# Local and sliding attention: SyncE issues a pair's stack loads ahead of the shift transfer

## The chip, the core and the metric

The kernel runs on one core of a Trainium2 chip. The core has TensorE (PE, matmuls), VectorE (DVE), ScalarE (ACT), GpSimd (POOL) and SyncE (SP), which here only issues transfers. Each engine runs its own list of instructions in order and waits for the others on semaphores; transfers are issued on the queue of an engine and carried out by 16 DMA engines. The metric is the time on the device in microseconds of one launch.

## What is computed

Eight blocks follow each other on 2048 tokens of width 128, each as x + block(layernorm(x)). The change touches two of them, both windowed attention with 16 heads of width 8: the local one (window 128, with biases and a feed-forward part) and the sliding one (window 64). Their core, shortened:

```python
q, k, v = (proj(Wq), proj(Wk), proj(Wv))
scores = jnp.einsum('bhnqd,bhnwkd->bhnqwk', qb, kg) * scale
scores = jnp.where(valid[None, None], scores, -1000000000.0)
p = jax.nn.softmax(scores.reshape(B, Hn, nb, BS, nw1 * BS), axis=-1)
out = jnp.einsum('bhnqwk,bhnwkd->bhnqd', p, vg)
```

## The kernel before, in words

`window_heads_stage` runs one attention layer by itself. It takes the 16 heads in 8 pairs (PAIRS). The two heads of a pair, g = 0 and 1, lie in the two halves of the partitions.

For each head, q and k in three bf16 parts (48 rows of 2048 tokens) lie in DRAM in `image_dram`. They are loaded to SBUF as `q_stack` and `k_stack`, with room for three pairs (STACKS = 3, pair h in buffer h % 3). A pair takes four loads of 192 KB (`load_half`, L1285).

PE computes the scores twice. First `max_units` (L1214), 8 units w = 0 to 7 a pair: DVE takes each row's maximum under the mask (L1373). The negated maxima are the shift. GpSimd splits them into three bf16 parts (L1406 to L1412), PE turns them into rows (`shift_rows`, L1224), ScalarE copies them out to `pair_rows` (L1341), and two transfers of 12 KB (`store_shift`, L1291) write them as rows 48 to 50 of the `q_stack` of each half: SyncE sends g = 0, GpSimd g = 1. Then `exp_unit` computes the scores again with these rows as three more rows of the contraction, 8 units u = 0 to 7 a pair: matmuls that add the mask (L1245), then the scores (L1253), and ScalarE takes the exponential (L1357). `pv_step` multiplies with V (L1275), 4 steps a pair.

The order on PE is written out: the max units of pair h run between the score units of the pairs before. Score unit u of pair e is due at LAG + u = 5 + u steps after the pair's first max unit, so units 0 to 2 of pair e run with the last three max units of pair e + 1, and units 3 to 7 with the first five of pair e + 2. In the first score unit of a pair PE waits for both halves of its shift (`shift_loaded`), ahead of the mask matmuls. At the first max unit of pair h PE waits for its four stack loads (`stack_loaded`). The rows of pair e + 1's shift are turned and copied at unit 5 of pair e (SHIFT_UNIT).

SyncE's order is the body that the change edits. `load_stacks(h)` waits, from the fourth pair on, until all 8 score units of pair h - 3 are done (`st_ready`), since these read the buffer to be loaded, and then issues the four loads. For e = 1 to 5 it loads pair e + 2, so it waits for the last score unit of pair e - 1. `rows_taken.after(e + 1)` is ScalarE's copy of pair e's shift rows.

Of the kernel before, what the change touches and what calls it, by code (L numbers as in the profile page):

```python
# [53 lines left out]
STACKS = 3  # L54
# [3 lines left out]
PAIRS = HEADS // 2  # L58
# [1061 lines left out]
def fetch_pair_outputs(c, sp, out_stored, out_taken, sums_loaded, sums_inverted, inverse_stored, fetched, last_stored):  # L1120

    for p in range(2):
        sp.wait_ge(*out_stored[p].after(len(range(p, PAIRS - 1, 2)) * 16))
    sp.dma_start(c.sums[0:EARLY * CHUNKS, :], c.pair_out[:, 0:EARLY, HD, :]).then_inc(sums_loaded.sem, 16)
    for k in range(CHUNKS):
        sp.dma_start(c.big[0:EARLY * HD, 0, k * CHUNK:(k + 1) * CHUNK], c.pair_out[k, 0:EARLY, 0:HD, :]).then_inc(fetched.sem, 16)
    sp.wait_ge(*sums_inverted.after(1))
    sp.dma_start(c.inverse_dram[0:EARLY].rearrange("h (k q) -> k h q", k=CHUNKS), c.sums[0:EARLY * CHUNKS, :])\
        .then_inc(inverse_stored.sem, 16)
    sp.wait_ge(*inverse_stored.after(16))  # L1130
    fetch_inverse(c, sp, 0, EARLY).then_inc(fetched.sem, 16)
    sp.wait_ge(*out_taken.after(PAIRS))
    sp.dma_start(pair_rows_out(c, PAIRS - 1), c.out_head[:, (PAIRS - 1) % 2, :]).then_inc(last_stored.sem, 16)
    sp.wait_ge(*last_stored.after(16))


def window_heads_stage(c, window, biases):
# [142 lines left out]
    def load_half(engine, h, g):  # L1280

        b = h % STACKS
        head = 2 * h + g
        for n, stack in enumerate((c.q_stack, c.k_stack)):
            engine.dma_start(rows_of(stack, b, g, ROWS, slice(0, N_TOK)), c.image_dram[n, :, head * HD:(head + 1) * HD, :])\  # L1285
                .then_inc(stack_loaded[b].sem, 16)

    def store_shift(engine, e, g):

        dst = rows_of(c.q_stack, e % STACKS, g, EXP_ROWS, slice(0, N_TOK))[ROWS:EXP_ROWS]  # L1290
        engine.dma_start(dst.rearrange("s (t n) -> s t n", n=P), c.pair_rows[g * PARTS * TILES:(g + 1) * PARTS * TILES, :])\  # L1291
            .then_inc(shift_loaded[g].sem, 16)

    with nc.Block() as block:

        @block.tensor
        def _(pe):
            scored = [0] * PAIRS
            weighed = [0] * PAIRS

            def catch_up(e, at):

                while weighed[e] < TPC and pv_due(weighed[e]) <= at:
                    pv_step(pe, e, weighed[e])
                    weighed[e] += 1
                while scored[e] < EXP_UNITS and exp_due(scored[e]) <= at:
                    exp_unit(pe, e, scored[e])
                    scored[e] += 1

            for h in range(PAIRS):  # L1310
                for w in range(STEP):
                    max_units(pe, h, w)
                    if h == 1 and w == 2:
                        shift_rows(pe, 0)
                        pe.wait_ge(*rows_taken.after(1))
                    if h > 1:
                        catch_up(h - 2, STEP + w)
                    if h:
                        catch_up(h - 1, w)
            for at in range(STEP, 2 * STEP):  # L1320
                catch_up(PAIRS - 2, at)
                catch_up(PAIRS - 1, at - STEP)
            for at in range(STEP, 2 * STEP):
                catch_up(PAIRS - 1, at)
# [103 lines left out]
        @block.sync  # L1428
        def _(sp):
            def load_stacks(h):  # L1430

                if h >= STACKS:
                    sp.wait_ge(*st_ready.after((h - STACKS + 1) * EXP_UNITS))
                for g in range(2):
                    load_half(sp, h, g)

            load_half(sp, 0, 0)
            for h in range(1, STACKS):
                load_stacks(h)
            for e in range(PAIRS):  # L1440
                sp.wait_ge(*rows_taken.after(e + 1))
                store_shift(sp, e, 0)
                if 1 <= e < PAIRS - STACKS + 1:
                    load_stacks(e + STACKS - 1)
            fetch_pair_outputs(c, sp, out_stored, out_taken, sums_loaded, sums_inverted, inverse_stored, fetched, last_stored)

    fetched.passed((CHUNKS + 1) * 16)
# [656 lines left out]
```

## Time and profile before

| | us |
|---|---|
| median of 3 runs | 3106.58 |
| lowest and highest | 3104.66, 3110.2 |
| the profiled execution | 3112.47 |
| its span | 3110.7 |
| PE busy in the span | 2581.2 (83%) |
| DVE busy | 2227.3 (72%) |
| ScalarE busy | 1511.3 (49%) |
| local attention's pairs | about 420 to 580 |
| sliding attention's pairs | about 980 to 1130 |

The span is what the profiler records between the first and the last instruction; the time of the execution is 1.8 us more. An engine is called busy while it works on an instruction, and its share over the whole span mixes stages with different limits, so the two attention layers are read by themselves. "Granted clock" is the share of full speed at which TensorE was allowed to run. Lines are those of the kernel before; a row of the timeline gives start, duration, engine, line, operation, tiles and count, and in brackets the idle time ahead of it and who ended that.

### The profile page before, as it was taken

The numbers are of one execution on the slowest core, as the hardware profiler recorded it, in microseconds if no ns is written. First come the engines' busy times: TensorE is split into PE (matmuls) and PEld (weight loads), VectorE is DVE, ScalarE is ACT, GpSimd is POOL, SyncE is SP. The second block draws the span as 40 slices with busy tenths as digits, with TensorE's granted clock in tenths as the row PEclk, the third lists the DMA queues.
The fourth block names the chain that finished last, engine by engine and source line by source line (L and its number), as shares of the span: only waits on it lengthen the run. The fifth ranks groups of instructions, "written<-read, shape, count | busy, mean of one in ns | idle before, by whom it ended". The sixth has DMA issues, their size and how long they took to land. (4 is left out here: it accounts for less than half of the span.)

```text
span 3110.7 us, 48178 instructions
## 1 busy us (share of the span) xinstructions
PE 2581.2 (83%) x17750; PEld 1275.2 (41%) x17750; DVE 2227.3 (72%) x5296; ACT 1511.3 (49%) x1891; POOL 362.6 (12%) x654
## 2 busy tenths in 40 slices
PE   6699747479994644999999996995699999999699
PEld 3588624358882431111111112884111111111488
DVE  6644576244446627999999993556799999996554
ACT  2222224232222421477777775321077777778322
POOL 4100221020002102000000001003000000000100
PEclk8799868779996875799999997996599999999799
DMA  2000031100003123000000001000300000001000
GB/s 53 22 22 21 0 123 57 45 15 22 16 12 112 58 56 112 15 26 23 25 28 28 29 19 48 16 20 2 112 15 29 28 29 29 29 29 35 18 25 25
DMA packets 71160, 110.95 MB, mean 36 GB/s; under 512 B 16471, under 2 KB 41949, under 8 KB 70445
## 3 DMA queue, kind: packets, MB, share of 16 engines
q1 hardware_dynamic: 62460, 93.99, 9.3%
q0 software_dynamic: 7744, 12.19, 1.3%
q8 instruction: 123, 2.02, 0.3%
q10 hardware_dynamic: 752, 2.10, 0.2%
q14 instruction: 81, 0.66, 0.1%
HBM read 66.84 MB, written 39.32 MB: 34 GB/s over the span
## 5 line engine op out<-in xcount | busy, mean ns | idle before, releaser
L1040 DVE TENSOR_REDUCE pair_mx<-ps 128x1 f32<-128x512 f32 x2048 | 1268.6, 683 | 39.8 <-PE ps L911 38.5
L1027 ACT ACTIVATE prob<-ps 128x1024 f32<-128x1024 f32 x1024 | 990.0, 1021 | 231.5 <-PE ps L937 229.9
L911 PE MATMUL ps<-k_stack,q_stack 48*128 48x512 bf16 x2048 | 643.8, 405 | 95.3 <-DMA k_stack<-image_dram 51.7
L951 PE MATMUL ps<-prob,v_head 128*32 128x512 f32 x4096 | 547.2, 606 | 1.3 <-ACT prob L1027 1.0
L911 PEld LDWEIGHTS ps<-k_stack,q_stack 48*128 48x128 bf16 x2048 | 148.6, 93 | 954.6 <-DVE pair_mx L1040 881.1
L1761 DVE TENSOR_TENSOR hid<-silu,ps 128x512 f32<-128x512 f32 x360 | 246.2, 686 | 370.5 <-PE ps L1698 251.0
L1730 ACT ACTIVATE silu<-ps 128x512 f32<-128x512 f32 x360 | 214.7, 598 | 575.1 <-PE ps L1698 567.0
L937 PE MATMUL ps<-q_stack,k_stack 51*128 51x512 bf16 x2048 | 439.9, 383 | 8.1 <-ACT prob L1027 4.7
L1710 PEld LDWEIGHTS ps<-wd,hid 128*128 128x128 f32 (+1 forms) x2880 | 364.3, 191 | 27.3 <-issue 2.6
L1710 PE MATMUL ps<-wd,hid 128*128 128x128 f32 (+1 forms) x2880 | 368.8, 275 | 0.4
L1698 PE MATMUL ps<-ht_part,wg_part 128*128 128x512 f32 (+1 forms) x1080 | 336.2, 420 | 16.1 <-PEq L300 14.8
L1698 PE MATMUL ps<-ht_part,wu_part 128*128 128x512 f32 (+1 forms) x1080 | 311.3, 397 | 2.5 <-DVE hid L1761 2.5
L1373 DVE CUSTOM_DVE_ANT_0 ps<-ps,mask 128x256 f32<-128x256 f32 (+2 forms) x512 | 180.1, 420 | 104.4 <-PE ps L1214 102.2
L1698 PEld LDWEIGHTS ps<-ht_part,wu_part 128*128 128x128 f32 (+1 forms) x1080 | 200.2, 186 | 57.6 <-DVE hid L1761 5.2
L1698 PEld LDWEIGHTS ps<-ht_part,wg_part 128*128 128x128 f32 (+1 forms) x1080 | 182.5, 188 | 43.7 <-issue 15.1
L1745 DVE SCALAR_TENSOR_TENSOR x<-ps,cw_now,x 128x128 f32<-128x128 f32 x544 | 152.9, 343 | 54.7 <-PE ps L1710 37.3
L1357 ACT ACTIVATE prob<-ps 128x1024 f32<-128x1024 f32 (+1 forms) x128 | 113.9, 917 | 133.1 <-PE ps L1253 132.8
L1214 PE MATMUL ps<-k_stack,q_stack 48*128 48x256 bf16 (+2 forms) x512 | 55.4, 303 | 137.4 <-DMA k_stack<-image_dram 104.4
L951 PEld LDWEIGHTS ps<-prob,v_head 128*32 128x32 f32 x4096 | 80.7, 108 | 120.1 <-issue 117.3
L937 PEld LDWEIGHTS ps<-q_stack,k_stack 51*128 51x128 bf16 x2048 | 103.6, 94 | 62.7 <-ACT prob L1027 45.8
L1069 POOL CAST shift<-rowmax 128x16 bf16<-128x16 f32 x32 | 6.3, 198 | 959.5 <-DVE rowmax L1044 959.5
L1629 POOL TENSOR_TENSOR wg_part<-wg,wg_part 128x352 fp32r<-128x352 f32 (+1 forms) x36 | 30.2, 839 | 681.9 <-ACT wg_part L1622 681.9
(181 smaller groups left out, 1769.1 us busy)
## 6 DMA issues: line engine op xcount, KB each, us to landing
q_stack<-image_dram SPq DMA_DIRECT2D x92, 192.0 KB
k_stack<-image_dram SPq DMA_DIRECT2D x92, 192.0 KB
image_dram<-parts SPq DMA_DIRECT2D x16, 768.0 KB, 4.3
out_dram<-out_head POOLq DMA_DIRECT2D x44, 256.0 KB, 4.8
image_dram<-parts SPq DMA_DIRECT2D x16, 512.0 KB, 5.2
image_dram<-parts SPq DMA_DIRECT2D x16, 256.0 KB, 5.2
qk<-out_dram SPq DMA_DIRECT2D x16, 224.0 KB
qk<-inverse_dram SPq DMA_DIRECT2D x4, 896.0 KB
```

Of the source, the lines that this page charges most:

```text
L911: nc.tensor.matmul(bank(c, MAX_BANKS[unit % len(MAX_BANKS)]), rows_of(c.q_stack, b, g, ROWS, slice(t * P, (t + 1) * P)), rows_of(c.k_stack ...
L937: ins = nc.tensor.matmul(bank(c, 2 * (u % 2) + g), rows_of(c.k_stack, b, g, EXP_ROWS, slice(kb * P, (kb + 1) * P)), rows_of(c.q_stack, b, ...
L951: ins = nc.tensor.matmul(out, c.v_head[:, e % 2, kb, :], unit, start=(kb == 0), stop=(kb == TILES - 1), skip_group_check=True)
L1027: nc.scalar.activation(c.prob[:, u % P_UNITS, :], c.ps[:, 2 * (u % 2) * CHUNK:2 * (u % 2) * CHUNK + UNIT], ACT.Exp, scale=scale).then_inc( ...
L1040: nc.vector.reduce_max(mx[:, w:w + 1], bank(c, MAX_BANKS[unit % len(MAX_BANKS)]), AX.X).then_inc(max_taken.sem, 1)
L1357: nc.scalar.activation(probs, scores, ACT.Exp, scale=scale).then_inc(exp_done.sem, 1)
L1373: ins = nc.vector.tensor_tensor_reduce(scores, scores, c.mask32[:, window, P - back:WIDE], 1.0, LOWEST, ALU.add, ALU.max, accum_out=mx[:, ...
L1698: ins = nc.tensor.matmul(bank(c, at + unit % 2)[0:m], w[:, p, u, j * P:j * P + m], c.ht_part[:, v, k * CHUNK:(k + 1) * CHUNK], start=(a == ...
L1710: ins = nc.tensor.matmul(bank(c, 4 + k % 2)[:, t * P:(t + 1) * P], c.hid[0:m, k % 2, j, t * P:(t + 1) * P], c.wd[0:m, p, j, :], start=(j = ...
L1730: nc.scalar.activation(c.silu[0:m, unit % 2, :], bank(c, unit % 2)[0:m], ACT.Silu).then_inc(silu_ready.sem, 1)
L1745: ins = nc.vector.scalar_tensor_tensor(tile, out, c.cw_now[:, p, k * TPC + t:k * TPC + t + 1], tile, ALU.mult, ALU.add)
L1761: nc.vector.tensor_tensor(c.hid[0:m, k % 2, j, :], c.silu[0:m, unit % 2, :], bank(c, 2 + unit % 2)[0:m], ALU.mult).then_inc(hid_ready.sem, 1)
```

## The change

In SyncE's loop over the pairs, the four stack loads, with the wait that precedes them, are now issued ahead of the wait for the shift rows and the shift's own transfer, for e = 1 to 5. Nothing else differs.

```diff
             for e in range(PAIRS):
+                if 1 <= e < PAIRS - STACKS + 1:
+                    load_stacks(e + STACKS - 1)
                 sp.wait_ge(*rows_taken.after(e + 1))
                 store_shift(sp, e, 0)
-                if 1 <= e < PAIRS - STACKS + 1:
-                    load_stacks(e + STACKS - 1)
             fetch_pair_outputs(c, sp, out_stored, out_taken, sums_loaded, sums_inverted, inverse_stored, fetched, last_stored)
```

SyncE before, in the local layer, from the loads of the third pair to those of the fifth. A row is one or more equal instructions; the brackets name the semaphores waited for (`full_shift_rows_taken` is `rows_taken`, `full_scores_ready` is `st_ready`):

```order
114 L1291 DMA q_stack_3<-pair_rows_3 3x16x128 [waits full_shift_rows_taken] x2
115 L1285 DMA q_stack_3<-image_dram 48x1x2048 [waits full_scores_ready]
116 L1285 DMA k_stack_3<-image_dram 48x1x2048
117 L1285 DMA q_stack_3<-image_dram 48x1x2048
118 L1285 DMA k_stack_3<-image_dram 48x1x2048
119 L1291 DMA q_stack_3<-pair_rows_3 3x16x128 [waits full_shift_rows_taken]
120 L1285 DMA q_stack_3<-image_dram 48x1x2048 [waits full_scores_ready]
```

The same place on SyncE in the changed kernel:

```order
114 L1291 DMA q_stack_3<-pair_rows_3 3x16x128 [waits full_shift_rows_taken]
115 L1285 DMA q_stack_3<-image_dram 48x1x2048 [waits full_scores_ready]
116 L1285 DMA k_stack_3<-image_dram 48x1x2048
117 L1285 DMA q_stack_3<-image_dram 48x1x2048
118 L1285 DMA k_stack_3<-image_dram 48x1x2048
119 L1291 DMA q_stack_3<-pair_rows_3 3x16x128 [waits full_shift_rows_taken]
120 L1285 DMA q_stack_3<-image_dram 48x1x2048 [waits full_scores_ready]
```

Two shift transfers stood ahead of the first four loads, and now only pair 0's does; pair 1's stands behind the four, and each later shift moves behind a group of four likewise.

PE, whose order is the same in both kernels, where pair 1's first score unit and pair 3's first max unit stand. `full_max_scores_taken` and `full_exp_done` are DVE's and ScalarE's semaphores, `full_shift_loaded_0` and `_1` those of the shift's two halves, `full_stack_loaded_0` that of the stack loads of buffer 0:

```order
476 L1245 MATMUL ps<-half_k,half_ident 128x512 [waits full_exp_done]
477 L1245 MATMUL ps<-half_k,half_ident 128x512 x3
478 L1253 MATMUL ps<-q_stack,k_stack 128x256 x2
479 L1253 MATMUL ps<-q_stack,k_stack 128x128 x2
480 L1214 MATMUL ps<-k_stack,q_stack 128x256 [waits full_max_scores_taken]
481 L1214 MATMUL ps<-k_stack,q_stack 128x256 x3
482 L1245 MATMUL ps<-half_k,half_ident 128x512 [waits full_exp_done,full_shift_loaded_1,full_shift_loaded_0]
```

```order
495 L1245 MATMUL ps<-half_k,half_ident 128x512 x3
496 L1253 MATMUL ps<-q_stack,k_stack 128x256 x4
497 L1214 MATMUL ps<-k_stack,q_stack 128x128 [waits full_max_scores_taken,full_stack_loaded_0]
498 L1214 MATMUL ps<-k_stack,q_stack 128x128
499 L1214 MATMUL ps<-k_stack,q_stack 128x256 x2
```

Nothing moved here. The last score unit of pair 0 (rows 476 to 479) raises the semaphore on which SyncE's loads wait; one max unit behind it stands the wait for the shift, and fifteen rows further the wait for the stack.

## Rows read from the trace of the kernel before

**Rows 1.** Busy time by stretch: PE, PEld, DVE, ACT, POOL; clock, DMA share, GB/s

```profile
420.00:580.00 160.00, 111.63 (x1703) 62.47 (x1704) 102.11 (x520) 67.96 (x79) 30.03 (x63) 0.82 0.16 50
980.00:1130.00 150.00, 92.56 (x1768) 60.13 (x1768) 85.79 (x520) 56.89 (x81) 21.00 (x61) 0.79 0.19 58
```

**Rows 2.** Waits of PE, 450:560, then 1005:1125: us in total, times, longest

```profile
PE ps L1214 <- DMA k_stack<-image_dram: 22.6, 5, 5.1
...
PE ps L1214 <- DMA k_stack<-image_dram: 27.8, 5, 6.2
```

**Rows 3.** Waits of SyncE's queue in the same two windows, same columns

```profile
SPq L1285 <- PE ps L1253: 14.8, 5, 3.0
...
SPq L1285 <- PE ps L1253: 13.7, 5, 2.9
```

**Rows 4.** Timeline of SyncE, one round of the local layer: start, us, instruction

```profile
474.31 0.78 SPq L1291 DMA_DIRECT2D q_stack<-pair_rows  x1
478.06 0.75 SPq L1285 DMA_DIRECT2D q_stack<-image_dram  x1
...
480.36 0.70 SPq L1285 DMA_DIRECT2D k_stack<-image_dram  x1
```

**Rows 5.** Timeline of PE and GpSimd in that round; idle time before in brackets

```profile
477.86 0.38 PE L1214 MATMUL ps<-k_stack,q_stack 48*128 48x256 bf16 x4
478.08 0.59 PE L1245 MATMUL ps<-half_k,half_ident 64*128 64x512 bf16 x4
...
481.20 0.38 PE L1214 MATMUL ps<-k_stack,q_stack 48*128 48x256 bf16 x4
...
484.82 0.24 POOL L1412 TENSOR_TENSOR pair_shift<-pair_rowmax,pair_shift 128x32 bf16<-128x32 f32 x1
...
486.80 0.50 PE L1214 MATMUL ps<-k_stack,q_stack 48*128 48x128 bf16 x4 [4.56 <-DMA k_stack<-image_dram]
...
493.58 0.26 PE L1224 MATMUL ps<-ident,pair_shift 128*96 128x128 bf16 x1
```

**Rows 6.** Transfers issued at 474:478: KB, median us from issue to landing

```profile
q_stack<-pair_rows POOLq DMA_DIRECT2D x1, 12.0 KB, 2.2
```

**Rows 7.** Timeline of SyncE: first load of the first and last rounds, each layer

```profile
458.52 0.78 SPq L1285 DMA_DIRECT2D q_stack<-image_dram  x1
...
536.80 0.74 SPq L1285 DMA_DIRECT2D q_stack<-image_dram  x1
...
1015.78 0.77 SPq L1285 DMA_DIRECT2D q_stack<-image_dram  x1
...
1087.62 0.73 SPq L1285 DMA_DIRECT2D q_stack<-image_dram  x1
```

**Rows 8.** Timeline of PE: the restarts that belong to them, of five each

```profile
467.23 0.50 PE L1214 MATMUL ps<-k_stack,q_stack 48*128 48x128 bf16 x4 [4.52 <-DMA k_stack<-image_dram]
...
545.23 0.50 PE L1214 MATMUL ps<-k_stack,q_stack 48*128 48x128 bf16 x4 [4.25 <-DMA k_stack<-image_dram]
...
1024.54 0.45 PE L1214 MATMUL ps<-k_stack,q_stack 48*128 48x128 bf16 x4 [5.40 <-DMA k_stack<-image_dram]
...
1096.40 0.45 PE L1214 MATMUL ps<-k_stack,q_stack 48*128 48x128 bf16 x4 [5.42 <-DMA k_stack<-image_dram]
```

**Rows 9.** Timeline of SyncE at the start, then issues at 0:60 with landing

```profile
7.66 0.36 SPq L172 DMA_DIRECT2D w_in<-in_L_attn_a_W_in_T_dram  x1
8.07 0.43 SPq L172 DMA_DIRECT2D conv_w<-in_L_attn_a_conv_w_dram  x1
...
w_in<-in_L_attn_a_W_in_T_dram SPq DMA_DIRECT2D x1, 256.0 KB, 2.6
...
conv_w<-in_L_attn_a_conv_w_dram SPq DMA_DIRECT2D x1, 4.0 KB, 2.4
```

**Rows 10.** Busy time by stretch as in rows 1: the stall and behind it

```profile
482.20:486.80 4.60, 0.04 (x2) 0.01 (x2) 1.24 (x7) 1.64 (x3) 1.62 (x5) 0.87 0.42 133
486.80:492.20 5.40, 5.40 (x58) 3.11 (x60) 2.56 (x15) 1.02 (x1) 0.00 (x0) 0.50 0.09 32
```

## The prediction

> **What bounds the kernel now.** The windows by stage come first. The change touches only the two windowed attention layers; they lie at 420 to 580 us and 980 to 1130 us of a span of 3110.7 us, and in them TensorE (PE) is busy 111.63 of 160 us and 92.56 of 150 us, DVE 102.11 and 85.79 [rows 1]. Neither engine is full, so something else sets the pace. The table of waits names it: in these layers the first matmul of a pair's max scores (L1214) makes PE wait for the stack loads, five times in each layer, 22.6 us in the first and 27.8 us in the second [rows 2]. The reader is to see that this is the only PE wait there that is long, and that it comes once a pair.
>
> Next, why the loads are late. The table of waits of SyncE's queue says that its first stack load (L1285) waits for PE's score matmuls L1253, five times a layer, 14.8 and 13.7 us in all, up to 3.0 us each [rows 3]. The timeline of SyncE shows one round: shift transfer issued at 474.31, the four loads at 478.06 to 481.06 (480.36 + 0.70) [rows 4]. Issuing the shift took 0.78 us, and SyncE then stood idle until 478.06. So the shift does not hold the loads back; the semaphore of the last score unit does.
>
> The timeline of PE on the same round tells what is between the issue and the stall: max scores for w = 5 at 477.86, then at 478.08 the mask matmuls that open the next pair's first score unit, and at 486.80 the max scores that had waited 4.56 us for the stack [rows 5]. That unit at 478.08 is the one that needs the shift rows of both halves.
>
> **What the change does to this, step by step.**
>
> Removed: nothing. Added: nothing. Five shift issues a layer move behind four stack issues, and with them behind the wait for the last score unit of the pair before. SyncE is the only queue whose order changes.
>
> Step 1, the loads. They start when the last score unit is done, as before. Gain: 0 us, since SyncE was idle ahead of each of them [rows 3, 4]. No reason in these rows lets them start sooner: the semaphore rises with PE, and the queue is empty then.
>
> Step 2, the issue of the shift. It could go when ScalarE has written the rows (474.31). Now it goes behind the fourth load, at 481.1, which is 3.0 us after the first load's issue and 6.8 us later than now. What is queued behind SyncE's wait: the shift itself only. Who waits for the shift: PE at 478.08. GpSimd sends the other half of the shift on its own queue as before, and PE needs both.
>
> Step 3, the landing. A shift alone lands 2.2 us after its issue (GpSimd's half [rows 6]). Behind four loads it is not alone. From the first load's issue to the PE's restart, 458.52 to 467.23 is 8.71 us, 536.80 to 545.23 is 8.43, and the mean of the five of the first layer is 8.70; in the second layer 1015.78 to 1024.54 is 8.76, 1087.62 to 1096.40 is 8.78, the mean of five 8.92 [rows 7, 8]. Two bounds for the time from first load issue to usable shift. Lower: 3.0 + 2.2 = 5.2 us, if the shift passes the loads. Upper: the loads' own end plus a whole load's turn; four loads fill 8.7 us less about 2.2 of latency, so 1.6 us each, hence 8.8 + 1.6 = 10.4 us. The nearest row for a small transfer behind a big one is at the start of the kernel: w_in (256 KB) issued at 7.66 lands after 2.6 us, at 10.3; conv_w (4 KB) issued at 8.07 lands after 2.4 us, at 10.5 [rows 9]. The small one does not pass and comes 0.2 us later. I take 0.4 us behind the stack: the shift has 12 KB and its issue is itself 0.7 us behind the last load's. So 9.1 us in the first layer and 9.3 in the second.
>
> Step 4, what PE loses. Today the 8.70 us hold about 4.2 us of PE's work (the end of one round: three score units, two max units, one product with V) and 22.6 / 5 = 4.5 us of idle. With the shift late, PE stops at 478.1 instead, and does that work behind the landing; when it comes to the next pair's stack, that has long landed, and the old stall is gone. One stall is replaced by a longer one, and the loss of a round is its length less the old one:
> first layer, 5 x (8.70 + 0.4) - 22.6 = 22.9 us;
> second layer, 5 x (8.92 + 0.4) - 27.8 = 18.8 us.
> Sum 41.7 us. In both layers the unit that needs the shift stands one max unit behind the score unit that releases the loads, so the same formula holds in the second. What had hidden the loads was the work behind the shift; now that cover is gone.
>
> Step 5, the clock. In the round shown the granted clock is 0.87 on average in the stall, since it falls in its course, and 0.50 in the 5.40 us after PE restarts [rows 10]; that is the lower of its two levels, 1.2 GHz against 2.4. The new stall still ends in a restart at half clock, but at another place of the round. I take as many microseconds at half clock as before, so 0; the slow stretch now covers the three score units instead of the first max units, both of PE's own work. If it lasted twice as long, another 5.4 us at half clock would hold only 2.7 us of full-clock work: up to 2.7 us a round lost, 27 us in all.
>
> Step 6, what comes late after that. The maxima of the pair end later, so GpSimd's split of the next shift does too, and the matmul L1224 needs it. Today the last max unit of a pair runs at 481.20, GpSimd's last split step ends at 485.06, 3.9 us behind it, and L1224 comes at 493.58 [rows 5], the stall and 6.8 us of work later. With the change the stall no longer lies between, but three score units, three max units and two products still do; from 486.80 to 493.58 the like took 6.8 us at mostly half clock, so at full clock some 4 us, plus the third score unit's 0.8. That is 4.8 us against 3.9: it stays hidden with about 1 us of room. If it did not, ScalarE's copy and the steps behind it would slip by the difference. The store of the pair's output moves behind the loads and no longer shares the engines with them; worth up to 0.3 us a round, inside the 0.4 above.
>
> A rule of the skill that speaks against this sum: the Trainium skill, DMA: Bandwidth & Descriptors, section Queues, rings and completion order, says that transfers of one issuing engine are spread over rings of up to 16 DMA engines and do not complete first in, first out. By that rule a 3-row shift might land ahead of the 48-row stacks, which is the second rival below. The start of the kernel [rows 9] shows the opposite, for one pair of transfers.
>
> **Time.** The profiled execution took 3112.47 us for a span of 3110.7, the median of three runs is 3106.58. The sum on the profiled execution gives 3154.2; on the median 3106.6 + 41.7 = 3148.3 us. This is what I predict.
>
> **Rivals.**
> A, a whole turn in the queue: the shift takes as long a turn as a load, 1.6 us instead of 0.4. Another 1.2 x 10 = 12 us: 3160 us. For it: nothing in the profile separates cost per transfer from cost per byte. Against it: conv_w is only 0.2 us behind w_in. 13%.
> B, not slower, the shift passes the loads. Place: PE's wait at the first score unit; price: 5.2 us from the first load's issue to the landing. A round loses only what this exceeds the old stall: 5.2 - 4.5 = 0.7 us in the first layer, nothing in the second where the old stall was 27.8 / 5 = 5.6 us. Total 5 x 0.7 = 3.5 us: 3110 us, within 0.2%. It decides at 4.5 us in the first layer and 5.6 in the second: landing sooner than that costs nothing, since the new stall only takes the place of the old. For it, the rule above; against it, [rows 9]. 8%.
> C, the clock: longer idle makes the half-clock stretch twice as long, 27 us more: 3175 us. For it: the idle doubles; against it: nothing in PE's work after the restart is less dense than now. 5%.
> D, it does what its words promise, and the loads start earlier by the 0.78 us of the shift's issue: 7.8 us less, 3099 us. Against it: SyncE is idle for up to 3.0 us ahead of each load [rows 3, 4]. 2%.
> My own case has the remaining 72%, and its range is 3138 to 3158: 1 us a round either way, for the landing and the clock.
>
> **Range and chances.** Low 3136, high 3165: holds my case and A, leaves out B, C and D, which are 15%. Faster by over 0.2%, which is 6.2 us and about what a measurement of this kernel can tell from none: 2%. Within 0.2%: 8%. Slower: 90%.
>
> **What would show it.** In the changed profile: the table of waits has a new PE wait at L1245 for q_stack from pair_rows, ten times, 8.5 to 10 us each (right); at 5 us (B); at 10.5 us or more (A). The old wait of L1214 for k_stack falls to the first ones only; if it stays beside the new one, step 4 is wrong. First load's issue still follows the last score unit at once, and the shift's issue is 3.0 us behind it (steps 1 and 2). The windows show the two layers longer by 23 and 19 us, and all others the same. A wait at L1224 for pair_shift would show step 6 wrong, and a granted clock at 0.50 for over 6 us after a restart, step 5.

## The result, and the profile after

| | before | changed |
|---|---|---|
| median | 3106.53 us (4 runs, 3104.66 to 3110.2) | 3145.34 us (4 runs, 3144.4 to 3147.7) |
| ratio | | 1.0125, 95% interval 1.0112 to 1.0138 |
| span of a profiled execution | 3110.7 us | 3145.9 us |

The changed kernel is 38.8 us slower. 41.7 us were forecast, and the time lies in the range.

The head of the page of the changed kernel's profile (busy time, share of the span, instructions). The engines do the same work as before in a longer span:

```profile
span 3145.9 us, 48178 instructions
...
PE 2581.4 (82%) x17750; PEld 1275.9 (41%) x17750; DVE 2226.2 (71%) x5296; ACT 1511.3 (48%) x1891; POOL 360.8 (11%) x654
```

The waits of PE in the local layer's rounds, then in the sliding layer's (us in total, times, longest), to be held against [rows 2]:

```profile
PE ps L1245 <- DMA q_stack<-pair_rows: 43.1, 5, 9.0
...
PE ps L1245 <- DMA q_stack<-pair_rows: 42.8, 5, 8.9
```

The ten waits of L1214 for the stack, 22.6 and 27.8 us, are gone, and ten waits of the first score unit for the shift rows have come, 43.1 and 42.8 us. That is 20.5 and 15.0 us more of waiting.

SyncE's queue in one round of the local layer (start, duration, instruction), to be held against [rows 4]:

```profile
480.97 0.75 SPq L1285 DMA_DIRECT2D q_stack<-image_dram  x1
481.77 0.71 SPq L1285 DMA_DIRECT2D k_stack<-image_dram  x1
482.52 0.70 SPq L1285 DMA_DIRECT2D q_stack<-image_dram  x1
483.26 0.70 SPq L1285 DMA_DIRECT2D k_stack<-image_dram  x1
484.01 0.78 SPq L1291 DMA_DIRECT2D q_stack<-pair_rows  x1
```

PE in the same round, to be held against [rows 5]:

```profile
480.60 0.33 PE L1253 MATMUL ps<-q_stack,k_stack 51*128 51x256 bf16 x4
480.77 0.38 PE L1214 MATMUL ps<-k_stack,q_stack 48*128 48x256 bf16 x4
489.73 1.04 PE L1245 MATMUL ps<-half_k,half_ident 64*128 64x512 bf16 x4 [8.58 <-DMA q_stack<-pair_rows]
...
495.75 0.34 PE L1214 MATMUL ps<-k_stack,q_stack 48*128 48x128 bf16 x4 [0.40 <-DVE pair_mx L1373]
...
500.49 0.26 PE L1224 MATMUL ps<-ident,pair_shift 128*96 128x128 bf16 x1
```

The last score unit of the old pair (480.60) releases the loads at 480.97 (score unit u of a pair is due 5 + u steps behind the first max unit of the next pair, not of its own). One max unit later PE stops for 8.58 us. When it reaches the next pair's first max unit at 495.75, the stack is there, and only DVE is waited for, 0.40 us.

SyncE's waits in the local layer (us in total, times, longest), against [rows 3]:

```profile
SPq L1285 <- PE ps L1253: 97.5, 5, 20.4
```

The wait for the last score unit was 14.8 us in all and is 97.5 us now. It has not become worse for the loads, since the queue formerly spent that time in its wait for the shift rows (77.2 us in 450:560). But now the shift stands behind it.

Busy time by stretch in the changed kernel (PE, PEld, DVE, ACT, POOL, granted clock, DMA share, GB/s): the stall, the time behind it, and what follows:

```profile
480.90:489.70 8.80, 0.25 (x6) 0.00 (x0) 1.79 (x10) 1.02 (x1) 0.00 (x0) 0.66 0.26 91
489.70:493.40 3.70, 3.67 (x40) 2.08 (x40) 1.64 (x8) 1.02 (x1) 0.00 (x0) 0.50 0.02 4
493.40:500.00 6.60, 5.85 (x103) 3.48 (x104) 4.90 (x26) 4.37 (x5) 2.13 (x7) 0.96 0.12 14
```

The clock falls in the stall (0.66 on average) and stays at 1.2 GHz for 3.7 us of work behind it, where [rows 10] showed 5.40 us. This round is not typical of both layers. PE's busy time over a whole layer tells more: the matmuls are the same, and at half clock they take longer (four of L1245 1.04 us at 489.73, and 0.59 at full clock in [rows 5]). From the second to the last shift matmul (L1224), first before, local and sliding, then changed:

```profile
454.18:565.12 110.94, 82.76 (x1319) 48.66 (x1315) 72.61 (x372) 51.56 (x60) 16.63 (x48) 0.86 0.18 51
1012.19:1112.47 100.28, 66.96 (x1320) 45.52 (x1315) 61.22 (x372) 41.54 (x60) 16.61 (x48) 0.83 0.19 57
...
452.38:585.53 133.15, 82.88 (x1319) 48.26 (x1315) 72.70 (x372) 51.65 (x60) 16.54 (x48) 0.81 0.15 43
1032.53:1149.88 117.35, 68.52 (x1321) 46.10 (x1315) 61.27 (x372) 41.68 (x60) 16.53 (x48) 0.78 0.17 48
```

PE's busy time rose by 0.1 us in the local layer and by 1.6 us in the sliding one.

Where the loss lies: from the second to the last shift matmul of the local layer it was 454.18 to 565.12, 110.9 us, and is 452.38 to 585.53, 133.2 us: 22.2 us more. In the sliding layer it was 1012.19 to 1112.47, 100.3 us, and is 1032.53 to 1149.88, 117.4 us: 17.1 us more. Between the two layers nothing moved (447.1 and 447.0 us). The two sum to 39.3 us. The spans of the two profiled executions differ by 35.2 us only, since what lies before and behind these stretches was 1.8 and 2.2 us shorter in the second. The medians differ by 38.8 us.

### The profile page after: what moved, and what is told of

Read it like the earlier page. It is cut to its first block and busy times, and to the rows that moved or that the text cites. A ratio compares the mean times of both kernels' runs of the same rounds, so it can differ in the third digit from the quotient of the medians.

```text
span 3145.9 us, 48178 instructions
## 1 busy us (share of the span) xinstructions
PE 2581.4 (82%) x17750; PEld 1275.9 (41%) x17750; DVE 2226.2 (71%) x5296; ACT 1511.3 (48%) x1891; POOL 360.8 (11%) x654
## 5 line engine op out<-in xcount | busy, mean ns | idle before, releaser
L1040 DVE TENSOR_REDUCE pair_mx<-ps 128x1 f32<-128x512 f32 x2048 | 1268.6, 683 | 39.4 <-PE ps L911 38.1
L911 PE MATMUL ps<-k_stack,q_stack 48*128 48x512 bf16 x2048 | 644.1, 405 | 94.8 <-DMA k_stack<-image_dram 51.8
L1698 PE MATMUL ps<-ht_part,wg_part 128*128 128x512 f32 (+1 forms) x1080 | 336.1, 420 | 16.0 <-PEq L300 14.8
L1245 PE MATMUL ps<-half_k,half_ident 64*128 64x512 bf16 (+1 forms) x512 | 80.1, 396 | 87.6 <-DMA q_stack<-pair_rows 85.9
L1214 PE MATMUL ps<-k_stack,q_stack 48*128 48x256 bf16 (+2 forms) x512 | 55.0, 301 | 89.3 <-DMA k_stack<-image_dram 54.5
```

The source lines that it names most:

```text
L911: nc.tensor.matmul(bank(c, MAX_BANKS[unit % len(MAX_BANKS)]), rows_of(c.q_stack, b, g, ROWS, slice(t * P, (t + 1) * P)), rows_of(c.k_stack ...
L1040: nc.vector.reduce_max(mx[:, w:w + 1], bank(c, MAX_BANKS[unit % len(MAX_BANKS)]), AX.X).then_inc(max_taken.sem, 1)
L1698: ins = nc.tensor.matmul(bank(c, at + unit % 2)[0:m], w[:, p, u, j * P:j * P + m], c.ht_part[:, v, k * CHUNK:(k + 1) * CHUNK], start=(a == ...
```

## The experiments

Each chip ran the kernel before beside them. Its median there is given, since chips differ by some us. The edits are shown shortened, against the changed kernel unless another is named; declarations of semaphores and tiles are left out.

### The changed kernel with the whole shift sent by GpSimd

```diff
# GpSimd, behind its wait for the rows
+                store_shift(pool, h, 0)
                 store_shift(pool, h, 1)
# SyncE
-            for e in range(PAIRS):
-                if 1 <= e < PAIRS - STACKS + 1:
-                    load_stacks(e + STACKS - 1)
-                sp.wait_ge(*rows_taken.after(e + 1))
-                store_shift(sp, e, 0)
+            for e in range(1, PAIRS - STACKS + 1):
+                load_stacks(e + STACKS - 1)
```

> The changed kernel, but GpSimd sends both halves of the shift on its own queue as soon as ScalarE has written the rows; SyncE sends the stack loads alone. Theory (the whole loss is the late landing of SyncE's half; the loads go out at the same moment as ever): as the kernel before, 3106 us, within 4, and the old waits of L1214 for k_stack are back, 5 a layer at 4 to 6 us. Rival (the changed place of the loads on SyncE's queue costs something by itself): it stays above 3115 us.

Measured: 3109.86 us against 3110.65, ratio 0.9997 (0.9988 to 1.0007). The long waits of PE in the two layers:

```profile
PE ps L1214 <- DMA k_stack<-image_dram: 23.4, 5, 4.9
...
PE ps L1214 <- DMA k_stack<-image_dram: 26.3, 5, 5.6
```

With the shift out of SyncE's queue, the loads' new place costs nothing and gains nothing that can be told from none. The whole loss is that of the shift which SyncE sends.

### The wait alone: SyncE waits for the last score unit, then shift, then loads

```diff
             for e in range(PAIRS):
                 if 1 <= e < PAIRS - STACKS + 1:
-                    load_stacks(e + STACKS - 1)
+                    sp.wait_ge(*st_ready.after(e * EXP_UNITS))
                 sp.wait_ge(*rows_taken.after(e + 1))
                 store_shift(sp, e, 0)
+                if 1 <= e < PAIRS - STACKS + 1:
+                    load_stacks(e + STACKS - 1)
```

> SyncE waits for the last score unit, then issues the shift, then the four loads: the shift is as late as its wait makes it, but nothing is queued ahead of it. Theory (the queue behind the loads makes the loss): the shift lands 2.2 us after the last score unit, PE waits 2.2 us there, the loads land 0.8 us later than before and PE waits some 3 us for them; 0.8 us a round lost, 8 us in all: 3114 us, or down to 3100 if the two short stalls keep TensorE at its full clock. Rival (the wait for the last score unit makes the loss): near the changed kernel, 3135 us or more.

Measured: 3115.91 us against 3110.65, ratio 1.0015 (1.0005 to 1.0024). PE's waits in the local layer:

```profile
PE ps L1214 <- DMA k_stack<-image_dram: 16.1, 5, 4.2
PE ps L1245 <- DMA q_stack<-pair_rows: 10.4, 5, 2.1
```

One round, SyncE's shift and PE's restart:

```profile
477.73 0.78 SPq L1291 DMA_DIRECT2D q_stack<-pair_rows  x1
...
480.03 0.39 PE L1245 MATMUL ps<-half_k,half_ident 64*128 64x512 bf16 x2 [2.11 <-DMA q_stack<-pair_rows]
```

A shift that is issued at the last score unit with nothing ahead of it costs PE 2.1 us. The loads behind it cost 3.2 us a round instead of 4.5. The loss is 5.3 us (8 were expected), and it includes that the loads go out 0.8 us later here. So the wait makes at most about 5 us of the changed kernel's loss, and the other 34 are the queue behind the loads.

### Two loads, the shift, two loads

```diff
             for e in range(PAIRS):
-                if 1 <= e < PAIRS - STACKS + 1:
-                    load_stacks(e + STACKS - 1)
+                loads = 1 <= e < PAIRS - STACKS + 1
+                if loads:
+                    sp.wait_ge(*st_ready.after(e * EXP_UNITS))
+                    load_half(sp, e + STACKS - 1, 0)
                 sp.wait_ge(*rows_taken.after(e + 1))
                 store_shift(sp, e, 0)
+                if loads:
+                    load_half(sp, e + STACKS - 1, 1)
```

> SyncE waits for the last score unit, issues the two loads of the first half, the shift, and the two loads of the second half. Theory (the queue is served in order, 1.6 us a load): the shift lands about 5.6 us after the first load's issue, PE waits that long there and hardly at all for the stack; 1.1 us a round lost in the first layer, 0.1 in the second, 6 us in all: 3113 us. If transfers passed each other it would land at 1.5 + 2.2 = 3.7 us and nothing would be lost: 3107 us. Rival (anything behind a load waits until all loads are done): 3145 us.

Measured: 3121.48 us against 3110.65, ratio 1.0031 (1.002 to 1.0043). SyncE's shift and PE's restart in one round (timelines of the two):

```profile
477.40 0.70 SPq L1285 DMA_DIRECT2D q_stack<-image_dram  x1
...
478.90 0.77 SPq L1291 DMA_DIRECT2D q_stack<-pair_rows  x1
...
483.49 1.03 PE L1245 MATMUL ps<-half_k,half_ident 64*128 64x512 bf16 x4 [5.90 <-DMA q_stack<-pair_rows]
```

From the first issue behind the last score unit to PE's restart it is 6.1 us with two loads ahead of the shift, 8.8 with four, and 2.3 with none (477.73 to 480.03 in the experiment above). The first two loads ahead cost 1.9 us each and the next two 1.3. So each load that stands ahead of the shift on SyncE's queue delays it, while the four behind it in the experiment above hardly did: 2.3 us there, and 2.2 for GpSimd's half alone [rows 6]. The landing had been expected at 5.6 us and the loss at 6 us; they were 6.1 and 10.8.

### The late half on GpSimd's own queue

```diff
# GpSimd, behind store_shift(pool, h, 1); SyncE sends the loads alone
+                if 1 <= h < PAIRS - STACKS + 1:
+                    pool.wait_ge(*st_ready.after(h * EXP_UNITS))
+                store_shift(pool, h, 0)
```

> GpSimd sends both halves on its own queue, but holds SyncE's former half back until the last score unit is done, so it goes out at the moment of the first stack load and shares only the 16 DMA engines with the loads. Theory (SyncE's queue order makes it late, not the shared engines): it lands 2.2 to 3 us after the last score unit, PE's wait there is about 2.5 us, the loads land as before and PE waits 2 us for them: no loss, 3107 us, or less if the clock stays up. Rival (the loads fill the DMA engines and hold any other transfer back): the landing is at 8 to 9 us and the time 3140 us or more.

Measured: 3102.66 us against 3110.65, ratio 0.9972 (0.9961 to 0.9983). GpSimd's late half with the first load beside it, and PE's restart:

```profile
476.57 0.70 SPq L1285 DMA_DIRECT2D q_stack<-image_dram  x1
...
476.84 0.59 POOL L1291 DMA_DIRECT2D q_stack<-pair_rows  x1 [3.13 <-PE ps L1253]
...
480.70 1.04 PE L1245 MATMUL ps<-half_k,half_ident 64*128 64x512 bf16 x4 [3.95 <-DMA q_stack<-pair_rows]
```

The shift lands 3.8 us after its issue with the four loads in flight, not 8: the loads don't fill the DMA engines so far that nothing passes. Yet it is later than the 2.3 us of a shift issued on SyncE's queue ahead of the loads. The expectation had the landing at 2.2 to 3 us and a second wait, for the stack, of 2 us; the landing came later and the second wait did not come. And the kernel is 8 us faster than before. The rounds' waits sum to 20.6 and 21.3 us, 8.5 us less than the 22.6 and 27.8 of [rows 2]. A stall that PE takes at the shift replaces the one at the stack, and this one is the shorter of the two.

### Room for four pairs, in both orders

```diff
-STACKS = 3
+STACKS = 4
```

> The kernel before with room for four pairs instead of three (STACKS = 4), so that a pair's stack is loaded a pair earlier. Theory (PE's idle at L1214 is the round trip of the loads): the 22.6 + 27.8 = 50.4 us of that wait go, and up to 2.7 us a round of half-clock loss with them: 3056 us, or down to 3030. Rival (DVE or ScalarE sets the pace as soon as the wait is gone): hardly below 3090 us.

> The changed kernel with STACKS = 4: the same late shift, 4 rounds a layer, but no old stall that it could take the place of. Theory (a round loses the new stall less the old one): 8 rounds at 8.7 us above the kernel with four stacks in the old order, 70 us, up to 92 us with the half-clock stretches that come back. Rival (a late shift costs a fixed amount a round, as in the changed kernel, 39 / 10 = 3.9 us): 31 us above it.

Measured on one chip, where the kernel before takes 3111.92 us: 3061.1 in the old order (ratio 0.9842, 0.9826 to 0.9859), and 3143.85 in the order of the change (1.0106, 1.0089 to 1.0123). PE's waits in the two layers of the second one:

```profile
PE ps L1245 <- DMA q_stack<-pair_rows: 35.4, 4, 9.2
...
PE ps L1245 <- DMA q_stack<-pair_rows: 35.5, 4, 9.5
```

In the old order the waits for the stack are gone and 50.8 us with them (about 50 to 76 were expected). Busy time of 70 us of the local layer in the kernel before (columns as in [rows 1]):

```profile
450.00:520.00 70.00, 53.49 (x860) 31.23 (x854) 49.51 (x252) 31.98 (x37) 11.49 (x34) 0.88 0.17 51
```

The same stretch in the kernel with four stacks in the old order:

```profile
450.00:520.00 70.00, 62.98 (x1125) 37.76 (x1121) 64.81 (x337) 43.35 (x51) 15.20 (x47) 1.00 0.23 65
```

DVE is busy 64.81 of 70 us there, and the clock stays at 1.00. PE's busy time over the whole launch falls by 23.8 us (2581.2 to 2557.4), but the time falls by no more than the waits. That DVE, nearly full, now sets the pace would explain it; this was not tried. In the new order the loss is 82.8 us for 8 rounds, 10.3 us a round, where the changed kernel loses 3.9. The stalls sum to 70.9 us, 8.9 a round. The other 1.5 us a round fits the stretch at half clock, which is new too: PE is busy 17.2 us longer over the launch than in the old order (2574.6 against 2557.4) for the same matmuls. So the loss is the new stall less the one it replaces, and there was nothing to replace.

### Four more small transfers ahead of the shift

```diff
                 if 1 <= e < PAIRS - STACKS + 1:
                     load_stacks(e + STACKS - 1)
+                    if e > 1:
+                        sp.wait_ge(*spare_loaded.after(16 * n_spare))
+                    for n in range(4):
+                        sp.dma_start(c.spare[3 * n:3 * n + 3, :].rearrange("s (t n) -> s t n", n=P), c.ident16[0:PARTS * TILES, :])\
+                            .then_inc(spare_loaded.sem, 16)
+                        n_spare += 1
```

> The changed kernel with four more small transfers of the shift's own shape (12 KB, into a spare tile that nobody reads) between the four loads and the shift. Theory (a small transfer takes next to no time in the queue): the shift is issued 6.2 us after the first load and lands at 9 to 9.5 us, at most 0.5 us later a round: 3145 to 3150 us on the scale where before is 3106.5. Rival A of the prediction (every transfer takes a turn of 1.6 us): 6.4 us a round later, 64 us: 3209 us.

Measured: 3159.47 us against 3111.92, 47.6 us above it (1.0159, 1.0142 to 1.0176), where the changed kernel is 38.8 above. SyncE and PE in one round; its lines are two further down:

```profile
481.57 0.78 SPq L1287 DMA_DIRECT2D q_stack<-image_dram  x1
...
484.69 3.05 SPq L1449 DMA_DIRECT2D spare<-ident  x4
487.79 0.70 SPq L1293 DMA_DIRECT2D q_stack<-pair_rows  x1
...
490.93 1.04 PE L1247 MATMUL ps<-half_k,half_ident 64*128 64x512 bf16 x4 [9.17 <-DMA q_stack<-pair_rows]
```

Four transfers of the shift's shape cost 8.8 us in ten rounds, 0.9 a round. Issuing them takes SyncE 3.05 us, but most of this passes while the loads are under way anyway: in this round PE restarts 9.36 us behind the first load's issue, where it was 8.76 without them. That is 0.2 us each, not 1.6: rival A falls. The expectation of at most 0.5 us a round was too low by 0.4.

### The same exchange in the full attention layers of the kernel before

```diff
             for e in range(HEADS):
+                if 1 <= e < HEADS - STACKS + 1:
+                    load_stacks(e + STACKS - 1)
                 sp.wait_ge(*rows_taken.after(e + 1))
                 store_shift(sp, e, 0)
-                if 1 <= e < HEADS - STACKS + 1:
-                    load_stacks(e + STACKS - 1)
```

> The kernel before with the same exchange made in the two full attention layers instead of the windowed ones (13 rounds each). There the first score unit of a head follows the last one of the head before by 3 steps, about 2 us, and PE does not wait for the stack loads at all. Theory (a round loses the new stall less the old one, here 0): 8.8 - 2 = 6.8 us in each of 26 rounds, 177 us: 3283 us, more if the half clock holds PE back afterwards. Rival (the edit costs 3.9 us a round wherever it is made): 101 us, 3208 us. Rival (DVE, which is the full engine there, hides it): under 3130 us.

Measured: 3333.41 us against 3111.92, ratio 1.0718 (1.07 to 1.0736). PE's waits for the shift in the whole kernel, and one of them in the timeline:

```profile
PE ps L937 <- DMA q_stack<-shift_rows: 186.8, 28, 8.1
...
1366.34 0.61 PE L937 MATMUL ps<-q_stack,k_stack 51*128 51x512 bf16 x2 [6.60 <-DMA q_stack<-shift_rows]
```

221.5 us lost in 26 rounds, 8.5 a round, where 6.8 a round and 177 us were expected. The wait itself was as expected: 186.8 us in 28 waits, 6.7 each, of which the kernel before has two, 1.4 us in all. The rest was only named as possible: PE is busy 44.4 us longer over the launch (2625.6 against 2581.2) for the same matmuls, which fits the stretches at half clock. DVE is the full engine of these layers (its L1040 is busy 498.1 of the 500 us of 1300:1800 in the kernel before), and its idle time behind PE's max scores tells nearly the whole loss, in the kernel before and in this one:

```profile
DVE pair_mx L1040 <- PE ps L911: 38.5, 7, 17.7
...
DVE pair_mx L1040 <- PE ps L911: 261.3, 69, 17.1
```

That is 222.8 us more. The same exchange costs 3.9 us a round in one place and 8.5 in another.

### The loads on two queues

```diff
# kernel before; SyncE
-                for g in range(2):
+                for g in range(2 if h < STACKS else 1):
                     load_half(sp, h, g)
# ScalarE, behind the last exponential of pair e
+                if e + STACKS < PAIRS:
+                    load_half(act, e + STACKS, 1)
```

> The kernel before, with the two loads of the second half of each later pair issued by ScalarE behind its last exponential of the round, about 2 us after SyncE's first load. Theory (the 1.6 us a load is the pace of one queue, not of the 16 DMA engines, which are 40% busy then): the last load lands about 7.4 us after the first issue instead of 8.7, 1.3 us a round less, 13 us: 3093 us where before is 3106.5. Rival (the queues share one pace, whatever issues): no gain or a few us of loss for ScalarE's 1.4 us of issuing, 3107 to 3112 us.

Measured: 3109.22 us against 3108.28, ratio 1.0001 (0.9991 to 1.0011). Both queues issued at the same moment, sooner than expected, and PE restarted as late as ever:

```profile
476.37 0.75 SPq L1285 DMA_DIRECT2D q_stack<-image_dram  x1
...
476.38 0.70 ACTq L1285 DMA_DIRECT2D q_stack<-image_dram  x1
...
485.21 0.50 PE L1214 MATMUL ps<-k_stack,q_stack 48*128 48x128 bf16 x4 [4.66 <-DMA k_stack<-image_dram]
```

8.84 us from first issue to restart, with half of the issuing time and two queues. Over the five rounds of a layer the mean is 8.97 us in the local one and 9.09 in the sliding one, where one queue took 8.70 and 8.92. The theory falls: 1.6 us a load is not the pace of one queue. Whatever sets it is shared by SyncE's and ScalarE's.

### The first pair's loads alone

```diff
# kernel with STACKS = 4, old order; in all four attention layers
             load_half(sp, 0, 0)
+            sp.wait_ge(*stack_loaded[0].after(LOADS * 16))
             for h in range(1, STACKS):
                 load_stacks(h)
```

> The kernel with four stacks in the old order (3061 us, where the kernel before took 3112 on the same chip), and in all four attention layers SyncE waits until the first pair's or head's four loads have landed before it issues those of the next ones. Theory (loads on two queues take turns, so the loads behind delay ScalarE's two of the first pair, which now land 10.4 us after issue): they land 2 to 4 us sooner, 4 layers: 8 to 16 us less, 3049 us. Rival (ScalarE's and SyncE's first loads do not share anything with the later ones): no gain, 3061 us.

Measured: 3061.53 us against 3108.28 of the kernel before, ratio 0.9852 (0.9836 to 0.9869), the same as without the wait (0.9842). The gain of 8 to 16 us that was expected did not come. In the local layer the first loads go out at 415.38 and PE starts at 424.10, 8.7 us for four loads again, though nothing follows them; with the others behind it was 414.31 to 423.12, 8.8 us. Here loads issued later do not delay those ahead. The 10.4 us of the kernel before in this place (413.35 to 423.80) is left unexplained.

### The late half on ScalarE's queue

```diff
# ScalarE, behind the last exponential of pair e, and ahead of the first one for pair 0; SyncE sends the loads alone
+                if e + 1 < PAIRS:
+                    act.wait_ge(*rows_taken.after(e + 2))
+                    store_shift(act, e + 1, 0)
```

> SyncE sends the loads alone, and its former half of the shift goes out on ScalarE's queue, behind the last exponential's issue of the round, so at the moment of the first stack load. With GpSimd in this place it landed after some 4 us and the kernel was 8 us faster than before. Theory (only what stands ahead of it on its own queue delays the shift): the same here, landing at 3 to 5 us, 3098 to 3107 us on the scale where before is 3106.5. Rival (SyncE's and ScalarE's queues are served by one unit in order of issue, as their loads took 8.8 us together whoever issued them): here too little stands ahead, one or two loads, so 4 to 5.5 us; only a landing at 8 us or more, and 3140 us, would show that a transfer waits for loads issued behind it.

Measured: 3120.63 us against 3109.89, ratio 1.0034 (1.0024 to 1.0044). One round:

```profile
478.03 0.70 SPq L1285 DMA_DIRECT2D q_stack<-image_dram  x1
...
478.04 0.72 ACTq L1291 DMA_DIRECT2D q_stack<-pair_rows  x1
...
482.54 1.04 PE L1245 MATMUL ps<-half_k,half_ident 64*128 64x512 bf16 x4 [4.32 <-DMA q_stack<-pair_rows]
```

PE restarts 4.5 us after the issue, 0.6 us later than with GpSimd's queue (476.84 to 480.70) and 4 us earlier than behind four loads. This is within the landing that both theories gave, so it does not tell them apart. But it puts in doubt that the own queue is all: with nothing ahead on it and the loads on another queue the shift takes 4.5 us, and 2.3 where SyncE issued it 0.8 us ahead of the loads. The time came out above the 3098 to 3107 us that were expected: here the last two pairs' shift waits for the last score unit too, so PE waits 7 times a layer instead of 5, and the waits sum to 28.1 and 28.8 us, 6.5 us more than in the kernel before.

### What the runs say together

PE's waits for transfers in the rounds of both layers, and the time, each against the kernel before (50.4 us of waits):

| kernel | waits, us | more waits | more time |
|---|---|---|---|
| GpSimd sends both halves at once | 51.0 | +0.6 | -0.8 |
| wait, shift, four loads | 55.9 | +5.5 | +5.3 |
| two loads, shift, two loads | 58.4 | +8.0 | +10.8 |
| changed kernel: four loads, shift | 85.9 | +35.5 | +38.8 |
| four loads, four small ones, shift | 94.8 | +44.4 | +47.6 |
| two queues for the loads, old order | 53.1 | +2.7 | +0.9 |
| late half by GpSimd | 41.9 | -8.5 | -8.0 |
| late half by ScalarE | 56.9 | +6.5 | +10.7 |
| four stacks, old order | 0.4 | -50.0 | -50.8 |
| four stacks, new order | 70.9 | +20.5 | +31.9 |

The sum of PE's waits tells the time within 3.5 us, but for the last row (11.4) and the one with ScalarE (4.2). In the last row PE's longer busy time comes on top of the waits, as told above. For the one with ScalarE the cause was not looked for. The fastest kernel tried is the one with room for four pairs in the old order, 1.6% faster than the kernel before.

## Why the prediction was right, and where its terms were off

Step 1, the loads go out as before, gain 0: held. The experiment with GpSimd sending both halves differs from the kernel before by less than its interval, so rival D falls too: it would have shown 7.8 us.

Step 2, the shift's issue 3.0 us behind the first load's: held, 480.97 to 484.01. The wait alone is worth at most 5.3 us of the 38.8.

Step 3, the landing: the rule was right and one term too large. The shift was taken to land 0.4 us later than the stack did; measured from the first load's issue to PE's restart are 9.16, 8.76, 8.21, 8.77 and 9.12 us in the local layer, mean 8.80 (8.70 before), and 8.65, 8.15, 8.65, 9.08 and 8.96 in the sliding one, mean 8.70 (8.92 before). The term measured 0.1 and -0.2 us, not 0.4. That is 4.6 us of the forecast. The ten waits are 8.02 to 8.98 us long, where 8.5 to 10 had been named. In the changed kernel nothing waits for the stack, so its own landing can't be read there. The loads may land sooner now because the store of the pair's output no longer runs beside them; this was not tried by itself.

Step 4, a round loses the new stall less the old: held, and the runs with four stacks show it most clearly, 10.3 us a round where no old stall is there, 3.9 where one is. With the measured landing the formula gives 5 x 8.80 - 22.6 = 21.4 and 5 x 8.70 - 27.8 = 15.7 us. The layers lost 22.2 and 17.1.

Step 5, the clock, 0 us: nearly so. The remainder is 0.8 and 1.4 us. In the local layer PE's busy time is 0.1 us more and its short waits for DVE 1.3 us more (4.4 to 5.7 between the same matmuls), so the remainder lies in these waits. In the sliding layer PE's busy time is 1.6 us more and the waits for DVE 0.8, so there the clock has the larger part. The half-clock stretch was shorter in the local round shown, 3.7 us against 5.40, but not on the whole. Rival C, 27 us, falls. Where a stall is new rather than moved, a round loses 1.5 us more than the stall, as the four-stack kernel showed. That the forecast lay so near the measured time is in part luck: the landing's 4.6 us too much met 2.2 us that were not in it.

Step 6, GpSimd's split stays hidden: held, with more room than forecast. The last max unit of the pair ran at 494.31 and the last split step, on GpSimd,

```profile
497.92 0.24 POOL L1412 TENSOR_TENSOR pair_shift<-pair_rowmax,pair_shift 128x32 bf16<-128x32 f32 x1
```

ended 3.9 us behind it, as before, while L1224 came at 500.49, 6.2 us behind it and not 4.8.

Rival A, a whole turn for the shift, falls by the landing, 8.8 us and not 10.4, and by the four small transfers: 0.2 us each. Rival B, the shift passes the loads, did not happen on SyncE's queue. Its point of decision could be tried all the same: with the late half on GpSimd's queue PE waited 4.1 us a round in the local layer, below the deciding 4.5, and the kernel was not slower. The text said that landing sooner than that costs nothing. In fact it gained 8 us, as the new stall less the old one is negative there: the waits sum to 41.9 us instead of 50.4.

The Trainium skill, DMA: Bandwidth & Descriptors, section Queues, rings and completion order, says that a transfer of one issuing engine is spread over up to 16 rings and that transfers need not complete first in, first out. By that rule the shift could have passed the loads. The same section says that each DMA engine takes the descriptors of a ring in their order. The trace agrees with this second part, as the shift did not pass: with none, two and four loads of 192 KB ahead, PE restarted 2.3, 6.1 and 8.8 us after the first issue of the round. The section Issuing engines are not separate DMA queues of the same page says that transfers run on the same 16 DMA engines whichever engine issued them, and that a second issuer saves only issuing time. The trace agrees for SyncE and ScalarE: two queues took 9.0 us for the four loads (local mean), one took 8.7.

## What to carry to other kernels

Before a transfer is moved on a queue, read both of its ends: what wait of the engine it comes to stand behind, and which instruction waits for what is now queued last. A small transfer that is needed soon goes ahead of large ones that are needed later, even if the large ones make the only wait that the profile shows; and the loss is about the new stall less the one it takes the place of, so the same edit cost 3.9 us a round where it replaced a stall and 8.5 to 10.3 where it replaced none. The old wait was cured by asking for the data a round earlier, with one more buffer, and not by its place in the queue.

## What the runs showed of the hardware

- Four loads of 192 KB took 8.7 and 8.9 us from first issue to use when one queue issued them, and 9.0 and 9.1 when SyncE and ScalarE issued two each (means of a layer's five rounds; single rounds lie between 8.3 and 9.8). The DMA engines' busy share over the changed kernel's stall was 0.26, and at most 0.41 in any one microsecond of it, so the engines themselves were not full. What sets this pace stays open.
- A transfer on GpSimd's queue, issued with the first of these loads, was not held behind them: it landed after 3.8 us, where it takes 2.2 alone. On ScalarE's queue it was 4.5 us to PE's restart. A shift on SyncE's queue with the loads behind it took 2.3. So loads on another queue, issued at the same moment, seem to cost it 1.6 to 2.2 us; what a lone transfer takes on ScalarE's queue was not measured.
- A 12 KB transfer more on SyncE's queue cost 0.2 us, a load of 192 KB 1.3 to 1.9 (means over four small ones and over two loads).
